# Histogram one-hots of a graph kernel: one compare per column of edges in place of two broadcast compares

## What was changed

Each one-hot is made by one `tensor_scalar` per column, which compares the row of numbers 0 to width - 1 with the column's value, held as a scalar per partition, instead of one `tensor_tensor` over all columns of the tile with both inputs broadcast. A full tile has 8 columns, so 16 instructions take the place of 2; the last tile has 5 columns. The semaphore that TensorE waits for is raised by the last of each eight.

```diff
             def one_hot(out_t, col, t, n, width):
-                V.tensor_tensor(out_t[:, 0:n, :], iota_b[:, 0:width].unsqueeze(1).broadcast_to((P, n, width)),
-                                col[:, bass.ds(t * HT, n)].unsqueeze(2).broadcast_to((P, n, width)), ALU.is_equal).then_inc(hot_ready, 1)
+                for c in range(n):
+                    last = V.tensor_scalar(out_t[:, c, :], iota_b[:, 0:width], col[:, bass.ds(t * HT + c, 1)], None, ALU.is_equal)
+                last.then_inc(hot_ready, 1)
```

## The computation

```python
h = relu(layernorm(x))
x_t = mlp2(h, W1n, b1n, W2n, b2n)          # leaky_relu between
e_t = mlp2(edge_attr, W1e, b1e, W2e, b2e)
msgs = x_t[src] * e_t * dp_scale
agg = segment_sum(msgs, dst, num_segments=12500)
x = x + layernorm(h + agg * res_w) * gamma + beta          # layer 0

h = relu(layernorm(x))
f = concat([h[dst], h[src] - h[dst]])
m = relu(f @ W1 + b1) @ W2 + b2
out = segment_max(m, dst, num_segments=12500)              # empty segments: 0
x = x + out                                                # layer 1
```

## The kernel as it stood

| | |
|---|---|
| median of 3 runs | 8866.71 us (8855.5 to 8866.85) |
| span of the profiled execution | 8844.2 us |
| GpSimd busy | 6569.7 us (74%) |
| TensorE busy | 5346.1 us (60%) |
| VectorE busy | 3576.9 us (40%) |
| ScalarE busy | 1767.8 us (20%) |
| chain that ended last | GpSimd 65%, issue 28%, DMA 3%, TensorE 3% |
| granted TensorE clock, 500 to 4000 us / 5000 to 8500 us | 1.00 / 0.54 |

### One profiled run, no edit

One profiled execution on the slowest core, in us unless ns is written; L12 is line 12 of the kernel. 1 busy time (PEld: TensorE's weight loads), 2 busy tenths in 40 slices (PEclk: granted clock), 3 DMA queues, 4 the chain that ended last, 5 costly groups with the idle time before them and its releaser, 6 DMA issues.

```text
span 8844.2 us, 80133 instructions
## 1 busy us (share of the span) xinstructions
PE 5346.1 (60%) x15268; PEld 2662.4 (30%) x15268; DVE 3576.9 (40%) x4605; ACT 1767.8 (20%) x2866; POOL 6569.7 (74%) x6572
## 2 busy tenths in 40 slices
PE   6767777767677776767523555555555555555551
PEld 3333333333333333333221222222222222222220
DVE  5444444444444444444462333333333333333333
ACT  2111111111111111111111222222222222222220
POOL 2777777777777777777787777777777777777777
PEclk9999999999999999999965555555555555555555
DMA  2222222222222222222212222222222222222221
GB/s 75 84 86 84 85 86 84 87 84 86 85 85 86 84 87 84 87 84 86 75 35 59 79 78 79 77 78 77 78 78 78 79 78 79 77 78 77 78 79 45
DMA packets 480577, 695.77 MB, mean 79 GB/s; under 512 B 147672, under 2 KB 149364, under 8 KB 480304
## 3 DMA queue, kind: packets, MB, share of 16 engines
q1 hardware_dynamic: 265390, 480.09, 16.0%
q0 software_dynamic: 214592, 215.35, 11.3%
q10 hardware_dynamic: 578, 0.13, 0.0%
HBM read 373.59 MB, written 321.09 MB: 79 GB/s over the span
## 4 chain that ended last, share of the span: by engine, by line
POOL 65%; issue 28%; DMA 3%; PE 3%; DVE 1%; POOLq 1%; ACT 0%; ACTq 0%; SPq 0%; DVEq 0%
POOL got_sb L402 60%; DMA got_sb<-node_table,idx_sb 3%; PE psum L614 2%; POOL agg_sb L415 2%; POOL agg_sb L430 1%; POOL first_rows L423 1%; PE psum L594 0%; POOLq L211 0%; PE psum L583 0%; DVE idx_sb L838 0%; DMA b2n_row<-in_b2n 0%; PE psum L610 0%; DVE h_sb L770 0%; DVE sq_sb L772 0%; POOLq L399 0%
## 5 line engine op out<-in xcount | busy, mean ns | idle before, releaser
L402 POOL DMA_INDIRECT got_sb<-node_table,idx_sb x6256 | 6183.1, 988 | 2139.9 <-issue 1963.2
L614 PE MATMUL psum<-ident,got_sb 128*128 128x128 f32 x3128 | 870.6, 434 | 2389.4 <-DMA got_sb<-node_table,idx_sb 2389.4
L614 PEld LDWEIGHTS psum<-ident,got_sb 128*128 128x128 f32 x3128 | 559.5, 217 | 3066.7 <-issue 1591.8
L639 PE MATMUL psum<-hid_sb,W2e_sb 128*128 128x512 f32 x782 | 811.3, 1141 | 603.4 <-DVE hid_sb L782 603.4
L968 DVE TENSOR_TENSOR_SCAN held_sb<-psum,held_sb,eT_sb 128x512 f32<-128x512 f32 x390 | 500.1, 1282 | 1045.9 <-ACT eT_sb L542 1045.9
L614 PE MATMUL psum<-ident,run_sb 128*128 128x128 f32 x3128 | 829.5, 421 | 2.1 <-DVE run_sb L987 2.1
L975 DVE TENSOR_TENSOR hid_sb<-held_sb,psum 128x512 f32<-128x512 f32 x391 | 268.7, 687 | 1353.1 <-PE psum L614 1353.1
L635 PE MATMUL psum<-attr_sb,W1e_sb 64*128 64x512 f32 x782 | 809.8, 1137 | 4.9 <-DMA attr_sb<-in_attr_streams 4.9
L487 ACT ACTIVATE rows_sb<-psum 128x512 f32<-128x512 f32 x782 | 459.9, 588 | 1590.0 <-PE psum L614 1590.0
L737 PE MATMUL psum<-act_sb,W_sb 128*128 128x512 f32 x782 | 748.6, 1061 | 0.1
L548 ACT ACTIVATE act_sb<-hid_sb 128x512 f32<-128x512 f32 x391 | 246.0, 629 | 2180.1 <-DVE hid_sb L975 2180.1
(11 more groups left out here) (125 smaller groups left out, 3905.0 us busy)
## 6 DMA issues: line engine op xcount, KB each, us to landing
scan_rows<-rows_sb SPq DMA_DIRECT2D x782, 256.0 KB, 2.1
got_sb<-node_table,idx_sb POOLq DMA_INDIRECT x6256, 2.4
first_rows<-zeros SPq DMA_DIRECT2D x391, 256.0 KB, 2.1
held_in<-first_rows SPq DMA_DIRECT2D x391, 256.0 KB, 2.7
attr_sb<-in_attr_streams SPq DMA_DIRECT2D x391, 128.0 KB, 2.6
seg_sb<-same_row SPq DMA_DIRECT2D x1564, 1.0 KB
node_table<-agg_sb SPq DMA_DIRECT2D x10, 560.0 KB
agg_sb<-scan_rows,last_idx POOLq DMA_INDIRECT x200, 2.8
```

What stands on the lines that cost most here:

```text
L402: pool.indirect_dma_start(got_sb[k][:, (2 * j + s) * D:(2 * j + s + 1) * D], None, table, bass.IndirectOffsetOnAxis(ap=idx_sb[k][:, s * J ...
L614: last = pe.transpose(bank[b][:, j * P:(j + 1) * P], rows(j), ident[:, :])
L639: pe.matmul(bank[1][:, :], W2e_sb[:, :], hid_sb[:, :], start=True, stop=True).then_inc(e_mm, 1)
```

## Expected

The prediction took GpSimd's chain of gathers to bound layer 0. A tile going from about 10.7 to 10.25 us saves 391 x 0.45 = 175 us, giving 8690 us, between 8600 and 8950.

## On the chip

The edit saved 3.0% of the run time.

The changed kernel takes 8596.44 us (8594.55 to 8597.63), the kernel before 8864.4 us in the same comparison: a ratio of 0.9699, with an interval of 0.9685 to 0.9713. The profiled execution has a span of 8594.1 us, 250.1 us less than before.

What follows compares the result with a forecast made beforehand.

Steps and rivals of the forecast that it cites:

- That the gathers bound layer 0, and the compares cost by holding them up: Layer 0: eight gathers a tile set GpSimd's pace; the compares cost only through one gather's stall, 1.76 us against 0.94.
- That a gather resumes when the compare under way ends: Layer 0: the stalled gather ends 0.90 us after the first compare gave way, as if it had waited for that compare.
- Why the change removes the wait: Layer 0 gathers: under the column compares, a gather waits for one short instruction, not for 1.1 us.
- The size: Layer 0: 0.45 us less a tile, times 391, gives 175 us less.
- The tile before: Layer 0 before the change: about 10.7 us a tile, from 741 gathers in 1000 us, against 10.1 us in layer 1.
- two waits on short instructions: Layer 0 gathers after the change: two such waits remain, 0.2 us a tile, for a tile of 10.25 us.
- The burst of compares: VectorE in layer 0: sixteen columns at 0.17 us each make 2.7 us, 0.6 more than now, which fits the slack.
- The way to the other side: VectorE and TensorE loop: columns at 0.25 us make a 4.0 us burst, an 11.05 us loop, about 8990 us; slower 0.25.
- the prediction's 7.05 us for the rest of that loop: VectorE and TensorE loop: transposes' start to the compares, plus the compares' end to the histogram's, takes 7.05 us.

## Looking back

### Why the prediction was right in kind and wrong in size

The main cause of the gain is that the gathers no longer wait behind the compares. GpSimd's gathers bound layer 0; each broadcast compare read both its inputs from SBUF, and a gather that started under one didn't end until 0.81 us after the compare had. Gathers of layer 0 took 1032 ns on average and take 951 ns with the change: 8 x 81 ns = 0.65 us a tile, times 391 tiles 253 us, against 250 us between the spans of the two profiled executions. A gather that nothing holds takes 944 ns, as all do in layer 1.

- **That the gathers bound layer 0, and the compares cost by holding them up.** Right, and shown. With the two long compares kept, and one of their inputs moved to PSUM, the kernel took 8578 us and its gathers 947 ns. With a spare two-input compare put into an idle gap of VectorE in the changed kernel it took 8712 us and 990 ns; with the spare compare's one input in PSUM 8586 us and 949 ns.
- **That a gather resumes when the compare under way ends.** Right for long instructions. In the trace before, the two compares run one behind the other, and wherever a gather starts between 0.18 and 0.56 us into the first (600 to 4000 us were read), it ends 0.9 us after the second one starts. The Trainium skill's page "SBUF — State Buffer", section "Who interferes with whom", says that a VectorE instruction with two SBUF inputs contends with a GpSimd instruction that reads SBUF, and that in a probe a `tensor_tensor` didn't stall a DMA. These gathers take their row indices from SBUF, and here the `tensor_tensor` did stall them, by 0.82 us in one tile (1.76 against 0.94 us). By the same section of the Trainium skill a VectorE instruction with at most one SBUF input, outside the two-port modes, doesn't contend with GpSimd. The 947 ns with one input in PSUM agree. The same section of the Trainium skill counts `tensor_scalar` among the operations that can contend in a two-port mode. Under the change's columns the gathers take at most 1.02 us between 600 and 4000 us, 0.08 us more than unheld ones, so little is left of that here.
- **Why the change removes the wait.** Wrong in the reason. The prediction said that a gather would then wait for one short instruction instead of a long one. With the sixteen columns kept, but with two SBUF inputs each, the kernel took 9126 us, more than with two long compares, and gathers 1121 ns. With two long compares of one SBUF input the wait was gone (947 ns). So the number of SBUF inputs decides whether a gather waits, and not the length. The trace before could have told this: gathers that started under the scan (1.28 us, one input from PSUM) took 0.94 us, those under the leaky ReLU (0.69 us, two SBUF inputs) 1.27.
- **The size: 175 us forecast, 268 measured (8864.4 to 8596.4).** This is the step that failed, in two terms of the sum. The tile before was taken as about 10.7 us, though 741 gathers in 1000 us, eight a tile, give 10.80. And 0.2 us a tile was kept for two waits on short instructions, a term that came of the wrong reason above. What is left over 944 ns is 8 x (951 - 944) ns = 0.06 us a tile, and the columns cause only part of it: between 600 and 4000 us (335 tiles) the gathers that start under columns lose 7.2 us together, 0.02 us a tile, and the 24 that start under a leaky ReLU lose 7.9 us. So the tile went from 10.80 to 10.15 us and not from 10.7 to 10.25: 0.65 us times 391, not 0.45. The sum also doesn't follow from its own terms, since 0.2 us on layer 1's 10.1 us gives 10.3 and not 10.25. The time fell 4 us below the range, whose lower end is about what removing the whole wait gives (10.80 to 10.10 us a tile, 274 us).
- **The burst of compares: 2.7 us forecast, to fit into the time that TensorE waits for gathered rows.** Measured 2.63 us, at 0.164 us a column where 0.17 was estimated. It fitted, but only just: TensorE's wait of 1.44 us for the gathered rows shrank to 0.20 and 0.46 us in two neighbouring tiles.
- **The way to the other side: columns that don't overlap, 0.25 us each, make the loop of VectorE and TensorE the longer one, 8990 us.** It didn't come. Single columns do last up to 0.5 us, but the median is 0.25 us and they overlap. (By its own terms, 0.35 us times 391 on top of 8867, it would have been about 9000 us.) The slower side was nearer in another way: with the columns in two-input form the burst grows by 0.4 us to 3.06 us, which with the prediction's 7.05 us for the rest of that loop is still under the changed kernel's 10.15 us a tile, yet the kernel is 2.9% slower, through the gathers' waits.

The reason for the long waits in a burst of short two-input instructions is open: gathers that start 0.59 us or less into it wait for at most one column (they take up to 1.08 us), and of 597 that start 1.2 us or more into it, with the wide columns first or the narrow ones, all but five wait for the burst's end.

### What to carry to other kernels

Where GpSimd's indirect DMAs bound a stage, look at which VectorE instructions read two SBUF operands there (the leaky ReLU reads one tile twice, and held gathers too), and line up the lengthened gathers with them in the timeline: the price is the wait of a gather that starts under one, not VectorE's own busy time. Give such an instruction one input as a scalar per partition or from PSUM; to cut it into short two-input pieces made it worse here (9126 us against 8871). The wait's size is the difference of one row, the gather's mean duration, between the stage with the wait and a stage without it; take that difference whole unless a row shows what would remain.

### What the runs showed of the hardware that was not expected

- Sixteen two-input compares, 0.17 to 0.20 us apart, held a gather for up to 1.74 us (2.68 against 0.94 us); one compare of 1.19 us held it for 1.04 us at most (1.98 us).
- In the run with the compares' one input in PSUM the profile gives a granted TensorE clock of 0.50 at 500 to 4000 us, the lower level, against 1.00 with the change. TensorE's rows of layer 0 had the same means in both (transposes of gathered rows 434 ns, the two matmuls of the edge MLP 1138 and 1141 against 1138 and 1142 ns, histogram 312 ns), and the two kernels took the same time (ratios 0.9694 and 0.9699). Of that kernel's four executions three show a mean clock of 0.54 and one 0.77, and their times lie within 3 us. What the figure of 0.50 stands for isn't shown.
